# The delta layer's first round gets its own order, with its decay tables on GpSimd

**Profile.** One profiled execution on the slowest core, in us unless ns is written; L12 is line 12 of the kernel. 1 busy time (PEld: TensorE's weight loads), 2 busy tenths in 40 slices (PEclk: granted clock), 3 DMA queues, 4 the chain that ended last, 5 costly groups with the idle time before them and its releaser, 6 DMA issues. The chain is left out here.

```text
span 872.3 us, 18547 instructions; the slowest of 8 cores (862.4 to 872.3 us)
## 1 busy us (share of the span) xinstructions
PE 779.1 (89%) x7533; PEld 656.6 (75%) x7562; DVE 547.8 (63%) x1249; ACT 381.2 (44%) x850; POOL 118.0 (14%) x100
## 2 busy tenths in 40 slices
PE   7888998789999999999999995787989999889597
PEld 3766995468888888888888884553469999647386
DVE  2646996967476767575757643365368888656143
ACT  2524662244454545454545431332147666344132
POOL 1000001541322222222222000000000000010000
PEclk9978998997999999999999998889979999999699
DMA  1006652111010101010100000320146666200773
GB/s 46 2 1 163 168 136 50 53 55 57 2 57 20 57 20 56 20 57 20 57 20 2 21 2 19 109 60 0 31 145 182 183 182 185 83 1 1 194 194 85
DMA packets 54414, 60.93 MB, mean 70 GB/s; under 512 B 8389, under 2 KB 43834, under 8 KB 54202
## 3 DMA queue, kind: packets, MB, share of 16 engines
q1 hardware_dynamic: 54330, 59.75, 24.0%
HBM read 59.61 MB, written 0.13 MB: 68 GB/s over the span
## 5 line engine op out<-in xcount | busy, mean ns | idle before, releaser
L97 PE MATMUL psum<-blank 128*128 128x512 bf16 x386 | 113.3, 433 | 19.1 <-PEq L102 7.4
L97 PEld LDWEIGHTS psum<-blank 128*128 128x128 bf16 x408 | 42.2, 109 | 72.0 <-issue 38.0
L1823 ACT COPY dh_Z<-psum 128x256 f32<-128x256 f32 x96 | 35.1, 373 | 114.2 <-PE psum L1614 111.6
L1966 DVE SCALAR_TENSOR_TENSOR dh_conv<-psum,dh_w,dh_conv 128x255 f32<-128x255 f32 (+2 forms) x144 | 59.9, 471 | 25.5 <-ACT dh_conv L1785 24.9
L272 POOL TENSOR_TENSOR b_rstd<-b_ve,minus_half 128x2 f32<-128x2 f32 (+1 forms) x18 | 12.6, 698 | 433.1 <-DVE b_ve L222 431.3
L478 PE MATMUL psum<-m_x_h,m_w_h 128*128 128x256 f32 x308 | 64.7, 293 | 1.4 <-DVE m_w_l L563 1.4
L478 PE MATMUL psum<-m_x_l,m_w_h 128*128 128x256 f32 x308 | 63.8, 290 | 0.0
L478 PE MATMUL psum<-m_x_h,m_w_l 128*128 128x256 f32 x308 | 63.4, 288 | 0.0
L547 ACT ACTIVATE m_silu<-psum 128x256 f32<-128x256 f32 (+1 forms) x104 | 36.9, 355 | 60.5 <-PE psum L478 60.3
L2024 DVE COPY_PREDICATED dh_ZT<-dh_masks,psum 128x256 f32<-128x256 int32 x96 | 43.1, 489 | 24.0 <-PE psum L1648 22.5
L1614 PE MATMUL psum<-ident,dh_ZT 128*128 128x128 f32 x384 | 52.4, 281 | 3.7 <-DVE dh_ZT L2024 3.5
(11 more groups left out here) (411 smaller groups left out, 1802.2 us busy)
## 6 DMA issues: line engine op xcount, KB each, us to landing
m_w<-in_ffn SPq DMA_DIRECT2D x50, 384.0 KB, 3.4
m_w_all<-in_ffn SPq DMA_DIRECT2D x50, 256.0 KB, 4.7
dh_w<-in_w_head SPq DMA_DIRECT2D x8, 780.0 KB, 4.6
m_w_down<-in_ffn SPq DMA_DIRECT2D x38, 128.0 KB, 4.0
dh_w_gate<-in_w_gatehead SPq DMA_DIRECT2D x8, 384.0 KB, 5.3
dh_w_out<-in_w_ohead SPq DMA_DIRECT2D x8, 384.0 KB, 3.1
df_w<-in_ffn SPq DMA_DIRECT2D x6, 384.0 KB, 6.6
m_w_down<-in_ffn SPq DMA_DIRECT2D x32, 64.0 KB, 3.3
```

What stands on the lines that cost most here:

```text
L97: pe.matmul(bank, self.blank[:, 0:P], self.blank[:], start=True, stop=True)
L1823: act.copy(packed(Z[:, q * GH:(q + 1) * GH, :], m), pairs(L[:, q, :].rearrange("p (n c) -> p n c", n=GH), m, 0)).then_inc(s["z_ready"], 1)
L1966: last = dve.scalar_tensor_tensor(out, src, tap_of(m, c, TAPS - 1 - back), out, ALU.mult, ALU.add)
```

**Timings so far.**

| what | value |
|---|---|
| time, median of 3 | 875.33 us (874.75 to 876.26) |
| profiled execution, slowest core (core 4) | span 872.3 us, granted clock 0.941 |
| spans of the 8 cores | 862.4 to 872.3 us |
| PE busy | 779.1 us (89%) |
| DVE busy | 547.8 us (63%) |
| ACT busy | 381.2 us (44%) |
| POOL busy | 118.0 us (14%) |

**Computes.**

```python
h = rmsnorm(x, rms1_w)
q = short_conv(h @ Wq, conv_q_w).reshape(b, t, H, DK)      # 4 taps, then silu
k = short_conv(h @ Wk, conv_k_w).reshape(b, t, H, DK)
v = short_conv(h @ Wv, conv_v_w).reshape(b, t, H, DV)
q, k = (l2norm(q), l2norm(k))
g = -jnp.exp(A_log) * jax.nn.softplus(h @ Wa + dt_bias)
beta = jax.nn.sigmoid(h @ Wb)
def step(S, inp):                                          # scanned over t
    qt, kt, vt, gt, bt = inp
    S = S * jnp.exp(gt)[..., None, None]
    mem = jnp.einsum('bhk,bhkv->bhv', kt, S)
    delta = (vt - mem) * bt[..., None]
    S = S + jnp.einsum('bhk,bhv->bhkv', kt, delta)
    o = jnp.einsum('bhk,bhkv->bhv', qt * scale, S)
    return (S, o)
gate = (h @ Wg).reshape(b, t, H, DV)
o = rmsnorm(o, gnorm_w) * jax.nn.silu(gate)
h2 = x + o.reshape(b, t, VD) @ Wo
```

**Modification.** The first group's preparation no longer runs as round -1 of the pipeline but as a `first_round` of each engine. Both projections and all convolutions of the first group come first. VectorE makes the first low weight parts; GpSimd evaluates the softplus polynomial (as separate adds and products) and splits the cumulated decay into parts, from copies that ScalarE takes out of PSUM. GpSimd clears only the gap columns of the three `qk` buffers at the start and the second and third group's `qT` and `kT` later; ScalarE clears the first `qT` and `kT`, `state` and `X`. The filler matmuls become 14 + 14 (they were 36 + 10) around the sums and 8 (24) ahead of the first transpose. `keep_busy`, `Chain` and the helpers called in the new order are those of the kernel before.

```diff
--- before.py
+++ after.py
@@ -1319,9 +1319,9 @@
                       (self.upto[:], d["upto"], self.loaded), (self.ones[:], d["ones"], self.loaded),
                       (self.pick[:], d["pick"], self.loaded)]
         self.LOADED = 16 * len(self.loads)
-        (self.chain_s, self.ab_ready, self.u_in, self.u_out, self.g_ready, self.c_ready, self.e_in, self.e_out,
+        (self.chain_s, self.poly_s, self.sums_s, self.ab_ready, self.u_in, self.u_out, self.v_ready, self.g_ready, self.c_ready, self.c_sb, self.e_in, self.e_out,
          self.parts_ready, self.ct_ready, self.ct_sb) = st.sems(
-            "t_chain ab_ready u_in u_out g_ready c_ready e_in e_out parts_ready ct_ready ct_sb")
+            "t_chain t_poly t_sums ab_ready u_in u_out v_ready g_ready c_ready c_sb e_in e_out parts_ready ct_ready ct_sb")
 
     def banks(self, L, T):
         cols = lambda bank, n: bank[:, 0:TPB * n].rearrange("p (t h) -> p t h", t=TPB)
@@ -1338,11 +1338,11 @@
         last.then_inc(self.ab_ready, 1)
 
     def pe_sums(self, pe):
-        self.core.keep_busy(pe, self.before_g, 36)
+        self.core.keep_busy(pe, self.before_g, 14)
         pe.wait_ge(self.g_ready, 1)
         pe.matmul(self.cp, self.upto[:], self.g[:], start=True, stop=True)
         pe.matmul(self.tp, self.ones[:], self.g[:], start=True, stop=True).then_inc(self.c_ready, 1)
-        self.core.keep_busy(pe, self.before_g, 10)
+        self.core.keep_busy(pe, self.before_g, 14)
         pe.wait_ge(self.parts_ready, 1)
         for n in range(TPB):
             last = pe.transpose(self.cTp[:, n * P:(n + 1) * P], self.parts[:, n, :], self.core.ident[:])
@@ -1356,6 +1356,11 @@
         act.activation(self.u[:], self.u[:], ACT.Exp, scale=-1.0)
         act.activation(beta, beta, ACT.Exp, scale=-1.0).then_inc(self.u_out, 1)
 
+    def act_copies(self, act):
+        act.wait_ge(self.c_ready, 1)
+        act.copy(self.tab[:, 0], self.cp)
+        act.copy(self.tab[:, 3], self.tp).then_inc(self.c_sb, 1)
+
     def act_sums(self, act):
         act.wait_ge(self.ct_ready, 1)
         act.copy(self.cT[:], self.cTp)
@@ -1364,12 +1369,12 @@
         act.activation(self.tab[:, 0], self.tab[:, 0], ACT.Exp)
         act.activation(self.tab[:, 3], self.tab[:, 3], ACT.Exp).then_inc(self.e_out, 1)
 
-    def dve_all(self, dve):
-        NT = TPB
-        z, u, v, sq, poly, g, c_rest = self.z, self.u, self.v, self.sq, self.poly, self.g, self.c_rest
-        grown, beta, minus_beta, tail = (self.tab[:, n] for n in range(4))
+    def dve_inputs(self, dve):
+        z, u, v = self.z, self.u, self.v
+        beta, minus_beta = self.tab[:, 1], self.tab[:, 2]
         chain = Chain(dve, self.chain_s)
-        over_t = lambda ap: ap[:].unsqueeze(1).broadcast_to([P, NT, H])
+        over_t = lambda ap: ap[:].unsqueeze(1).broadcast_to([P, TPB, H])
+        dve.memset(self.parts[:], 0.0)
         dve.wait_ge(self.loaded, self.LOADED)
         dve.wait_ge(self.ab_ready, 1)
 
@@ -1382,33 +1387,41 @@
 
         chain(dve.tensor_scalar(v[:], u[:], 2.0, None, ALU.add))
         chain(dve.reciprocal(v[:], v[:]))
-        chain(dve.tensor_tensor(v[:], u[:], v[:], ALU.mult))
-        chain(dve.tensor_tensor(sq[:], v[:], v[:], ALU.mult))
-        chain(dve.tensor_scalar(poly[:], sq[:], 1.0 / 17, None, ALU.mult))
-        for c in range(15, 1, -2):
-            chain(dve.scalar_tensor_tensor(poly[:], poly[:], 1.0 / c, sq[:], ALU.add, ALU.mult))
-        chain(dve.scalar_tensor_tensor(poly[:], poly[:], 1.0, v[:], ALU.add, ALU.mult))
-        chain(dve.tensor_scalar(poly[:], poly[:], 2.0, None, ALU.mult))
-        chain(dve.scalar_tensor_tensor(poly[:], z[:], 0.0, poly[:], ALU.max, ALU.add))
-        chain(dve.tensor_scalar(poly[:], poly[:], -1.0, None, ALU.mult))
-        dve.tensor_tensor(g[:], poly[:], over_t(self.a_log), ALU.mult).then_inc(self.g_ready, 1)
+        dve.tensor_tensor(v[:], u[:], v[:], ALU.mult).then_inc(self.v_ready, 1)
         chain(dve.tensor_scalar(beta, beta, 1.0, None, ALU.add))
         chain(dve.reciprocal(beta, beta))
-        dve.tensor_scalar(minus_beta, beta, -1.0, None, ALU.mult)
-        dve.memset(self.parts[:], 0.0)
-        dve.wait_ge(self.c_ready, 1)
-
-        chain(dve.tensor_copy(c_rest[:], self.cp))
+        dve.tensor_scalar(minus_beta, beta, -1.0, None, ALU.mult).then_inc(self.v_ready, 1)
+
+    def pool_g(self, pool):
+        z, v, sq, poly, g = self.z, self.v, self.sq, self.poly, self.g
+        chain = Chain(pool, self.poly_s)
+        pool.wait_ge(self.v_ready, 1)
+        chain(pool.tensor_tensor(sq[:], v[:], v[:], ALU.mult))
+        chain(pool.tensor_scalar(poly[:], sq[:], 1.0 / 17, None, ALU.mult))
+        for c in range(15, 1, -2):
+            chain(pool.tensor_scalar(poly[:], poly[:], 1.0 / c, None, ALU.add))
+            chain(pool.tensor_tensor(poly[:], poly[:], sq[:], ALU.mult))
+        chain(pool.tensor_scalar(poly[:], poly[:], 1.0, -2.0, ALU.add, ALU.mult))
+        chain(pool.tensor_tensor(poly[:], poly[:], v[:], ALU.mult))
+        chain(pool.tensor_scalar(z[:], z[:], -1.0, 0.0, ALU.mult, ALU.min))
+        chain(pool.tensor_tensor(poly[:], z[:], poly[:], ALU.add))
+        pool.tensor_tensor(g[:], poly[:], self.a_log[:].unsqueeze(1).broadcast_to([P, TPB, H]), ALU.mult).then_inc(self.g_ready, 1)
+
+    def pool_sums(self, pool):
+        c_rest, grown, tail = self.c_rest, self.tab[:, 0], self.tab[:, 3]
+        chain = Chain(pool, self.sums_s)
+        pool.wait_ge(self.c_sb, 1)
+
+        chain(pool.tensor_copy(c_rest[:], grown))
         for n in range(3):
             part = self.parts[:, :, n * SLOT:(n + 1) * SLOT]
-            chain(dve.tensor_copy(self.part_b[:], c_rest[:]))
-            last = dve.tensor_copy(part, self.part_b[:])
+            chain(pool.tensor_copy(self.part_b[:], c_rest[:]))
+            last = pool.tensor_copy(part, self.part_b[:])
             if n < 2:
                 chain(last)
-                chain(dve.tensor_tensor(c_rest[:], c_rest[:], part, ALU.subtract))
+                chain(pool.tensor_tensor(c_rest[:], c_rest[:], part, ALU.subtract))
         last.then_inc(self.parts_ready, 1)
-        chain(dve.tensor_copy(grown, self.cp))
-        dve.tensor_tensor(tail, self.tp, grown, ALU.subtract).then_inc(self.e_in, 1)
+        pool.tensor_tensor(tail, tail, grown, ALU.subtract).then_inc(self.e_in, 1)
 
 
 def delta_heads(core, st, opening):
@@ -1482,7 +1495,8 @@
     tok = lambda n: slice(n * P, (n + 1) * P)
     tokens = lambda t: slice(t * P, (t + 1) * P)
     by_tile = lambda ap: ap.rearrange("p (t h) c -> p t (h c)", t=NT)
-    FILLED = 12
+    FILLED = 4
+    filled = lambda g: FILLED + 2 * min(g, 2)
     CONSTS = 48
     GROWN, BETA, MINUS_BETA, TAIL = range(4)
     level = lambda g, lv, q: g * (2 * NL) + (2 * lv + q + 1)
@@ -1495,7 +1509,7 @@
 
     def rounds(one_round):
 
-        for i in range(-1, NG + 1):
+        for i in range(NG + 1):
             one_round(i, 0 <= i < NG, i >= 1, i + 1 < NG)
 
     @block.sync
@@ -1554,7 +1568,7 @@
 
         def a_transpose(g, m):
             if g == 0:
-                core.keep_busy(pe, L[:, 0], 4 if m else 24)
+                core.keep_busy(pe, L[:, 0], 4 if m else 8)
             pe.wait_ge(s["act_ready"], 2 * g + m + 1)
             for t in range(NT):
                 for c in range(PARTS3):
@@ -1756,8 +1770,20 @@
             if i + 2 < NG:
                 p_project(i + 2, 0)
 
-        p_project(0, 0)
-        tables.pe_sums(pe)
+        def first_round():
+            p_project(0, 0)
+            p_project(0, 1)
+            tables.pe_sums(pe)
+            a_transpose(0, 0)
+            a_transpose(0, 1)
+            a_gate(0)
+            a_back(0)
+            a_late(0)
+            a_kk(0)
+            a_kq(0)
+            p_project(1, 0)
+
+        first_round()
         rounds(one_round)
 
     @block.scalar
@@ -1853,7 +1879,7 @@
                 if l_too:
                     l_z(i, lv)
                 if a_too:
-                    if lv == 0 and i + 1:
+                    if lv == 0:
                         p_tap(i + 1, 0)
                     if lv == 1:
                         p_tanh(i + 1, 0)
@@ -1887,12 +1913,36 @@
             if t_too:
                 o_turn(i - 1)
 
-        act.copy(flat(x_parts[HI][:]), flat(core.xT[:])).then_inc(s["x_hi"], 1)
-        for k in range(KC):
-            p_round(0, k)
-        tables.act_inputs(act)
-        p_tap(0, 0)
-        tables.act_sums(act)
+        def clear(buf, columns):
+            zeros = core.blank[:].unsqueeze(1).broadcast_to([P, -(-columns // BANK), BANK])
+            act.copy(buf.rearrange("p (a b) -> p a b", b=min(columns, BANK)), zeros[:, :, 0:min(columns, BANK)])
+
+        def first_round():
+            act.copy(flat(x_parts[HI][:]), flat(core.xT[:])).then_inc(s["x_hi"], 1)
+            for k in range(KC):
+                p_round(0, k)
+            tables.act_inputs(act)
+            p_tap(0, 0)
+            p_tap(0, 1)
+            p_round_gate(0)
```

(70 more changed lines are left out.)

**Estimate beforehand.** The prediction took a chain of waits in the delta layer's opening as the bound, with GpSimd the new limit: squares 10.3 us earlier, less about 0.9, gave -9.4 us, taken as 8. It named 867.3 us, between 863.5 and 871.5.

**Outcome.** The kernel now needs 1.1% less time.

The changed kernel takes 867.62 us (median of 17 runs), where the kernel before takes 876.85 us (17 runs beside it): a ratio of 0.9894 with a 95% interval of 0.9868 to 0.9919, which is a gain of 7.1 to 11.6 us. A second comparison, taken later, gave 0.9923 (0.9888 to 0.9959). In some executions of either kernel the cores of one die run at a lower clock and take some per cent longer (914.48 us in one of the changed kernel, cores 4 to 7 at 0.84 to 0.88; 913.17 us in one of the kernel before, cores 0 to 3 at 0.86 to 0.89); medians are over all executions, ratios and means over several executions leave those out.

What follows compares the result with a forecast made beforehand.

Steps and rivals of the forecast that it cites:

- A chain of waits: Serial opening of the delta layer: no engine is the limit; VectorE's add of 2, 8.20 us, ends when GpSimd's clears end.
- Two small operations of 1.8 us each: VectorE, beside GpSimd's low parts: freed from 1.8 us each, they give back low weight parts costing about 1 us each.
- the polynomial's input: VectorE, opening of the delta layer: the input of the softplus polynomial is ready near 157.4 us.
- GpSimd takes 11.5 us: GpSimd, the new limit: 21 chained operations, the gate's low part, 9 more: 7.0 + 1.8 + 2.7 us, parts ready near 169.
- TensorE waits some 2 us for g: TensorE in the opening: a wait of some 2 us for g may cost clock, one reason to take 8 us.
- ScalarE squares q and k 10.3 us earlier: ScalarE, behind TensorE's transposes and eight fillers: squares of q and k start near 172.3 us instead of 182.58.
- 0.9 us given back: Behind the squares: the second group's weights are rounded on both sides of a clear of X, costing about 0.9 us.
- The sum of 9.4, taken as 8: Whole kernel: terms sum to -9.4 us, taken as 8 for possible clock loss and longer GpSimd semaphore steps.
- the margin of 1.4 us: Whole kernel: allowance between the summed 9.4 us and the 8 taken, for TensorE's clock and GpSimd's semaphore steps.
- The way to a slower kernel: GpSimd's 30 chained steps at 0.7 us last 21 us, squares start near 184, time about 877.5; slower had chance 0.05.

**Why the prediction was right.**

The main cause of the gain is that VectorE no longer stands behind GpSimd's clears. In the kernel before one add of 64 columns (the add of 2) lasted 8.20 us because GpSimd cleared buffers in an unbroken run. With only the clears moved, and every other order kept, the opening of the layer (from the cast of x to the solver's first transposes) fell from 48.6 to 43.9 us. Of these 4.75 us 3.3 are the earlier sums of the decay; most of the other 1.4 is TensorE's clock, since on seven of eight cores the wait of 3.15 us ahead of the sums was followed by the lower clock (ten filler matmuls in 3.44 to 4.47 us, with the clears moved in 2.32). With the filler matmuls (on blank data that nothing reads) that had covered the same stall cut from 36 to 14 as well, the opening fell to 39.5, below the 40.8 us of the whole change. So moving the clears and cutting the fillers is enough for all of the shorter opening; projecting and convolving first, and the decay tables on GpSimd, were not needed for it.

The spans bear this out in part. The mean span of the eight cores fell by 4.6 us with the clears moved, by 7.6 with the fillers cut too, and by 8.0 with the change. In the time, which is that of the slowest core, the two edits took 0.9947 (0.9914 to 0.9980) of the time before and the change 0.9923 (0.9888 to 0.9959) on the same chip: gains of 1.8 to 7.5 us and of 3.6 to 9.8 us. These overlap, so it stays open whether the new order adds something to the time.

The converse is less sharp. The change with all clears put back in one run had an opening of 44.8 us, 4.0 longer than with them moved and 3.8 shorter than before, and its time was 1.0002 (0.9964 to 1.0039) of the time before. There the new order did shorten the opening: the sums start no earlier than before (18.7 us after the cast, 18.5 before), but the squares follow 9.1 us behind them instead of 13.9, as the convolutions run beside GpSimd's chain. It gave less than moving the clears alone did.

Point by point:

- **A chain of waits bounds the opening, and the add of 2 held by the clears is a link of it: right.** Putting a wait behind each clear, with the clears where they were, cut the add from 8.2 to 1.03 us. The trace of the kernel before shows the same: the add ends at 165.36, the last clear at 165.31 (core 4). The 1.03 us are those of one clear (0.95); in the 8.20 us nine clears began one after the other, so a run without gaps kept VectorE out for longer than one of them.
- **Two small operations of 1.8 us each, held beside GpSimd's low parts, pay for making the low parts on VectorE: right in size.** They took 1.79 and 1.75 us before (core 4) and 0.19 and 0.23 in the change (core 1). The low parts took 0.92 us each on VectorE, and the polynomial's input was ready 5.8 to 6.5 us after the cast, by core (median 5.8); the forecast was 6.1.
- **GpSimd takes 11.5 us from the input of the softplus polynomial to the parts into which the summed decay is split (7.0 + 1.8 + 2.7): this term was too small.** It measured 14.9 us on the slowest core: 8.86 for the 21 chained steps (0.42 each with the step between them, the forecast had 0.33), 2.6 for the gate's low part, 3.6 for the nine last. The last two were stretched beside VectorE's silu: the low part by 0.8 us, and a copy of 64 columns took 0.96 us, without it 0.24. The median of the cores is 14.8. Nor is GpSimd the only limit: with the polynomial back on VectorE the parts were ready no earlier.
- **TensorE waits some 2 us for g, the decay's logarithm, which may cost clock: it was 3.7 to 3.8, and it did.** In the stretch behind it the granted clock was 0.52 on the slowest core. So 14 fillers took 5.96 us instead of 3.19 (4.41 to 5.96 by core), and the transposes behind them started 0.7 us after the parts were ready (174.06 to 174.76 us). The kernel before paid the same kind of price on seven cores, which the forecast, from the one core that did not, could not see.
- **ScalarE squares q and k 10.3 us earlier: 8.6 by the medians of the cores, from 32.4 to 23.7 us after the cast.** Besides the longer chain, the forecast read the kernel before on its slowest core, whose opening was the shortest of the eight (47.5 us, the median is 48.6).
- **0.9 us given back by the second group's rounding around a clear: right.** From the squares to the solver's levels it is 16.3 us before and 17.1 after, and the second projection waits for GpSimd's low part.
- **The sum of 9.4, taken as 8: the opening gained 7.8.** The time gained 9.2 (7.1 to 11.6) and, in the second comparison, 0.9923, which is 6.8 us. That the forecast of 867.3 lies 0.3 us from 867.62 is partly luck: it started from 875.33 us, where the kernel before measured 876.85 beside the change, and took off 8 where 9.2 were gained; and in the sum the GpSimd term was 3.4 us too small, of which the margin of 1.4 us covered most of what reached the opening.
- **The way to a slower kernel, 0.7 us for each GpSimd step: it did not happen.** The steps of the polynomial took 0.42.

One thing the prediction did not ask: whether the gain needed the new order. For the shorter opening it did not, and the new order has limits of its own. With the polynomial put back on VectorE, g was ready 5.4 us earlier and the solver's levels started 2.4 us later. ScalarE's copies of the sums stood behind a tanh and three clears, so the parts came 0.2 us later than in the change; TensorE had by then idled 6.38 us, and at a granted clock of 0.50 its eight fillers took 3.62 us instead of 1.89. With all clears put back on GpSimd, the changed kernel took 1.0002 (0.9964 to 1.0039) of the time before.

**What to carry to other kernels.**

A tiny VectorE operation that lasts microseconds can be a wait, as the add of 64 columns was (8.20 us, without the clears 0.20): look at what GpSimd runs over the same stretch, and whether it ends when that does. The clears that were not needed yet were not free here, though GpSimd is busy for only 118.0 us of the span; look whether such clears can move behind the tensor-scalar chains (the opening fell by 4.75 us), or at least have their run broken (the add fell to 1.03 us). When a stall is removed, look at once for the filler that had been sized to cover it: here 36 filler matmuls kept 4.4 us of the shorter opening until they were cut. And read such a change in the stretch that it acts on, core by core: the slowest core of the kernel before had the shortest opening of the eight.

**What the runs showed of the hardware.**

- A run of back-to-back clears on GpSimd held a tensor-scalar operation of VectorE for 8.20 to 8.22 us, to the end of the run, on every core of the kernel before. In the changed kernel with the same run put back the first such operation ended with the clear beside it on six cores (0.38 to 0.85 us) and was held over many clears on two (5.53 and 4.65). What decides it was not tried.
- Two subtractions of 768 columns with two SBUF operands were not held by clears (1.83 us together in the changed kernel with the clears put back, as in the change without them), but one of 64 columns took 1.75 us beside a GpSimd subtraction of 768 in the kernel before and ended with it (at 156.42 and 156.35 on core 4); in the change it took 0.23.
- The hold goes both ways. Beside GpSimd's low part, VectorE's two silu products took 3.47 us on core 4 of the changed kernel, where they take 1.95 in the kernel before, without it. On cores 0, 1 and 6 the first product kept its 0.95 us instead, and the low part took 2.55 to 2.64 us, where it takes 1.81 without. Where with the clears put back a tensor-scalar operation got in between two clears, the second of them took 0.04 to 0.05 us longer (core 2: 0.90 instead of 0.85 at 156.32, 1.00 instead of 0.95 at 158.06).
- After the same wait of 3.14 to 3.16 us ahead of the sums in the kernel before, TensorE's clock fell on seven cores (ten fillers in 3.44 to 4.47 us; granted clock 0.50 from 172 to 178 us on core 5) and stayed up on one (2.32 us; 1.00 on core 4).
